# Input terms of two state-space states, made on VectorE from a row that ScalarE puts into PSUM

### What is the reference?

```python
delta = jnp.clip(jax.nn.softplus(dt_raw @ W_dt + b_dt), DT_MIN, DT_MAX)
A = -jnp.exp(A_log)
dA = jnp.exp(delta[..., None] * A)                        # (batch, 1024, 256, 16 states)
dBu = delta[..., None] * u[..., None] * Bm[:, :, None, :] # the input terms
def step(h, inp):
    dA_t, dBu_t, C_t = inp
    h = dA_t * h + dBu_t
    y_t = jnp.einsum('bdn,bn->bd', h, C_t)
    return (h, y_t)
_, y = jax.lax.scan(step, h0, ...)
out = ((y.transpose(1, 0, 2) + u * D) * jax.nn.silu(res)) @ W_out
```

### What does the change do?

For states 6 and 12 of the first half GpSimd makes no terms. ScalarE copies the row of B into PSUM bank 5 two steps ahead, and VectorE multiplies `du` by it just before its `carry`. The ring of B rows, the waits for terms and TensorE's first use of bank 5 are counted accordingly.

```diff
--- before.py
+++ after.py
@@ -288,6 +288,9 @@
         def by_dve(n):
             return n - sum(m < n for m in BY_POOL)
 
+        def terms(k):
+            return k - sum(m < k for m in BY_DVE)
+
         def each(v, n):
             return v.unsqueeze(2).broadcast_to([P, n, BLK])
 
@@ -438,8 +441,10 @@
                     sp.wait_ge(S["b_out"][h], 16)
 
                 old = k - B_RING
-                after(sp, "dBu0_r", old + 1)
-                after(sp, "dBu1_r", old + 1)
+                after(sp, "dBu0_r", terms(old + 1))
+                after(sp, "dBu1_r", terms(old + 1))
+                if old in BY_DVE:
+                    sp.wait_ge(S["b_turn"], BY_DVE.index(old) + 1)
                 sp.dma_start(bs[k % B_RING], b_d[n:n + 1, h * HALF:(h + 1) * HALF].broadcast_to([P, HALF])).then_inc(S["b_in"][k % B_RING], 16)
                 if k - NST in (1, 2, 3, 4, 5):
                     i = k - NST - 1
@@ -539,7 +544,7 @@
 
             for k in range(STEPS):
                 h = k // NST
-                for g in range(2):
+                for g in range(0 if k in BY_DVE else 2):
                     if k % NST == 0:
                         pool.wait_ge(S["du_r"], 2 * h + g + 1)
                     pool.wait_ge(S["b_in"][k % B_RING], 16 * (k // B_RING + 1))
@@ -752,9 +757,18 @@
                 act.wait_ge(S["gt_p"], i + 1)
                 act.activation(hb[:, i, :], bank(2 + i % 2)[:, 0:F], ACT.Silu).then_inc(S["tg_r"], 1)
 
+            def b_row(n):
+
+                act.wait_ge(S["b_in"][n % B_RING], 16 * (n // B_RING + 1))
+                act.wait_ge(S["hb_r"], OWN)
+                after(act, "term_r", 2 * BY_DVE.index(n))
+                act.copy(bank(5), bs[n % B_RING]).then_inc(S["b_turn"], 1)
+
             for k in range(STEPS):
                 for g in range(2):
                     decay(k, g)
+                if k + 2 in BY_DVE:
+                    b_row(k + 2)
                 if k == SILU_AT:
                     for i in range(2):
                         hidden_gate(i)
@@ -1134,6 +1148,7 @@
             pe.wait_ge(S["dl_r"], 4)
             pe.wait_ge(S["du_r"], 4)
             pe.wait_ge(S["grid_r"], 2)
+            pe.wait_ge(S["term_r"], 2 * len(BY_DVE))
             for g in range(2):
                 pe.matmul(bank(2 + g), through_D[:, g, :], u[:, g, HALF:N], start=True, stop=False)
             for n in range(2):
@@ -1432,7 +1447,10 @@
             prefix_sizes()
 
             def terms_ready(k, g):
-                dve.wait_ge(S[("dBu0_r", "dBu1_r")[g]], k + 1)
+                if k in BY_DVE:
+                    dve.wait_ge(S["term_r"], 2 * BY_DVE.index(k) + g + 1)
+                else:
+                    dve.wait_ge(S[("dBu0_r", "dBu1_r")[g]], terms(k) + 1)
                 dve.wait_ge(S["dA_r"], 2 * k + g + 1)
 
             def carry(n, g):
@@ -1478,7 +1496,16 @@
                 rounding(link_q, v, tq)
                 dve.tensor_tensor(v, v, tq, ALU.subtract).then_inc(S["grid_r"], 1)
 
+            def term(n, g):
+
+                dve.wait_ge(S["b_turn"], BY_DVE.index(n) + 1)
+                after(dve, "h_s", 2 * (n - RING) + g + 1)
+                dve.tensor_tensor(dBu[g][n % RING], du[:, g, 0:HALF], bank(5), ALU.mult).then_inc(S["term_r"], 1)
+
             for k in range(NST):
+                if k in BY_DVE:
+                    for g in range(2):
+                        term(k, g)
                 for g in range(2):
                     carry(k, g)
                 if k == RAW_AT:
@@ -1519,6 +1546,7 @@
 WARM = 72
 PACE = (7, 4)
 BY_POOL = (2, 5, 8, 11, 14)
+BY_DVE = (6, 12)
 OUT_AT = (4, 5)
 FFN_WEIGHTS_AT = (0, 1)
 TURN_AT = (2, 3, 4, 5, 6, 7)
@@ -1536,7 +1564,7 @@
     "own_r", "a_neg", "s1_p", "mask_r", "max_r", "nm_hi", "nm_rest", "nm_mid", "nm_lo", "nmT_p", "nmT_r", "mp_in", "s2_p", "p_r", "pv_p", "o_c", "den_r",
     "att_r", "wo_p", "sorted", "xs_in", "xsT_p", "xsT_r", "a_p", "g_p", "sa_r", "h_r", "hid_pad", "hidT_p", "hidT_r", "o_p", "ys_r", "ys_out", "x0_r",
     "xs_pad", "xnT1_p", "xnT1_c", "xnT1_r", "conv_p", "u_r", "dt_p", "z_r", "ex_r", "sp_r", "dl_r", "du_r", "gate_p", "gate_r", "bc_p", "bc_r", "bh_r",
-    "dBu0_r", "dBu1_r", "sfx_r", "sfx_pad", "dA_r", "h_s", "c_out", "hp_r", "cc_p", "hc_r", "y_r", "yg_r", "xq_r", "xqT_p", "xqT_r", "gt_p", "gu_p", "tg_r", "hb_r",
+    "dBu0_r", "dBu1_r", "sfx_r", "sfx_pad", "dA_r", "h_s", "c_out", "hp_r", "b_turn", "term_r", "cc_p", "hc_r", "y_r", "yg_r", "xq_r", "xqT_p", "xqT_r", "gt_p", "gu_p", "tg_r", "hb_r",
     "q_step", "scale_r", "scaled_r", "grid_r", "q_done", "hqT_p", "hqT_r", "dn_p", "ld_p", "fin_r", "o_out",
 )
```

### What did one profiled run look like?

One profiled execution on the slowest core, in us unless ns is written; L12 is line 12 of the kernel. 1 busy time (PEld: TensorE's weight loads), 2 busy tenths in 40 slices (PEclk: granted clock), 3 DMA queues, 4 the chain that ended last, 5 costly groups with the idle time before them and its releaser, 6 DMA issues. The chain is left out here.

```text
span 342.1 us, 5670 instructions; the slowest of 8 cores (332.7 to 342.1 us)
## 1 busy us (share of the span) xinstructions
PE 260.7 (76%) x2006; PEld 164.9 (48%) x2006; DVE 220.9 (65%) x458; ACT 161.6 (47%) x248; POOL 138.2 (40%) x151
## 2 busy tenths in 40 slices
PE   0889737899939999998999898986740328787665
PEld 0446324677717777776767687342410103442213
DVE  3475557995334433336862449647698789889993
ACT  2271237277624444430237645346785774444450
POOL 7300545200000000004433200008999998898990
PEclk9996555699969999999999999999685566999999
DMA  6767851009986311111110000059411796210001
GB/s 177 203 235 129 167 139 51 15 20 303 301 170 134 94 31 33 31 33 48 33 34 28 17 2 3 0 79 197 126 64 35 122 246 158 62 62 0 1 0 31
DMA packets 26019, 30.88 MB, mean 90 GB/s; under 512 B 4736, under 2 KB 18496, under 8 KB 25160
## 3 DMA queue, kind: packets, MB, share of 16 engines
q1 hardware_dynamic: 24552, 28.23, 34.0%
q0 software_dynamic: 1024, 2.10, 1.9%
q10 hardware_dynamic: 416, 0.20, 0.4%
HBM read 24.32 MB, written 6.09 MB: 89 GB/s over the span
## 5 line engine op out<-in xcount | busy, mean ns | idle before, releaser
L536 POOL DMA_INDIRECT x_in<-sorted_y_d,slot x8 | 7.7, 960 | 103.9 <-DMA sorted_y_d<-sres 93.0
L637 ACT ACTIVATE pt<-ps 128x1024 f32<-128x1024 f32 x32 | 32.4, 1024 | 24.7 <-PE ps L899 24.7
L547 POOL TENSOR_TENSOR ks<-du,qs 128x512 f32<-128x512 f32 x32 | 39.6, 1268 | 0.0
L1296 DVE TENSOR_REDUCE negmax<-ps 128x4 f32<-128x768 f32 x32 | 30.0, 955 | 13.6 <-PE ps L881 5.9
L1113 PE MATMUL ps<-w1T,ident 128*128 128x512 f32 x44 | 23.9, 673 | 14.1 <-DVE w1T L1458 14.0
L897 PE MATMUL ps<-mask_k,identb 128*128 128x256 bf16 x128 | 32.0, 284 | 3.0 <-DVE negmax L1296 3.0
L724 ACT ACTIVATE ps<-delta,A_s 128x512 f32<-128x512 f32 x32 | 21.9, 692 | 21.6 <-DVE w1T L1452 21.3
L899 PE MATMUL ps<-qs,ks 76*128 76x128 bf16 x256 | 31.9, 224 | 0.0
L522 POOL DMA_INDIRECT sorted_x_d<-xn,slot x16 | 15.7, 980 | 34.4 <-DVE slot L1261 23.8
L876 PE MATMUL ps<-ks,qs 73*64 73x192 bf16 x256 | 21.3, 309 | 10.6 <-ACT ps L617 5.1
L1364 DVE TENSOR_TENSOR by_turns<-by_turns,ps 128x352 f32<-128x352 f32 x23 | 12.0, 521 | 26.1 <-PE ps L992 25.9
(11 more groups left out here) (275 smaller groups left out, 571.5 us busy)
## 6 DMA issues: line engine op xcount, KB each, us to landing
qs<-b_d SPq DMA_DIRECT2D x32, 256.0 KB, 6.2
w1T<-in_w1T SPq DMA_DIRECT2D x2, 1408.0 KB, 12.2
ks<-k_parts_d SPq DMA_DIRECT2D x36, 72.0 KB
qs<-q_parts_d SPq DMA_DIRECT2D x12, 192.0 KB
sorted_x_d<-zeros SPq DMA_DIRECT2D x1, 1472.0 KB, 8.5
cs<-c_d SPq DMA_DIRECT2D x5, 256.0 KB, 10.6
w2T<-in_w2T SPq DMA_DIRECT2D x2, 512.0 KB, 15.9
sorted_y_d<-u SPq DMA_DIRECT2D x4, 256.0 KB, 2.3
```

What stands on the lines that cost most here:

```text
L547: pool.tensor_tensor(dBu[g][k % RING], du[:, g, h * HALF:(h + 1) * HALF], bs[k % B_RING], ALU.mult).then_inc(S[("dBu0_r", "dBu1_r")[g]], 1)
L637: act.activation(pt[i % 2][:, :, :, :], bank(2 * (i % 2), 2), ACT.Exp, scale=float(DH) ** -0.5).then_inc(S["p_r"], 1)
L1296: dve.tensor_reduce(negmax[:, i, :].rearrange("p (b h) -> p b h", b=2), score_rows(s, i), AX.X, ALU.max, negate=True).then_inc(S["max_r"], 1)
```

### What were the times without the change?

| | before |
|---|---|
| median of 3 runs | 346.49 us (lowest 346.16) |
| profiled execution, its own time | 344.59 us |
| span of the profile (slowest core, 1) | 342.1 us |
| spans of all cores | 332.7 to 342.1 us |
| busy: PE / DVE / ACT / POOL | 260.7 / 220.9 / 161.6 / 138.2 us |
| first half of the states, POOL's terms | 230.4 to 277.7 us |
| second half, VectorE's first scan to last product | 280.1 to 334.2 us |

### What was expected?

VectorE and ScalarE, waiting for each other in turns, were taken to set the pace around the change. 2.3 us added less 0.9 us regained made 1.4 us slower: 347.9 us, 8 times in 10 between 346.3 and 349.4 us.

### Did it help?

New time over old: 1.0087, so slower.

| | before | after |
|---|---|---|
| median of 20 runs each | 346.25 us | 348.74 us |
| ratio, with 95% interval | | 1.0087 (1.0055 to 1.012) |
| profiled execution's own time | 344.59 us | 346.67 us |
| POOL busy (page) | 138.2 us | 133.5 us |
| carry of state 5 to first scan | 20.56 us | 22.75 us |

The account below looks back on a forecast made before the run.

Parts of the forecast that it names:

- each pair of multiplies: VectorE's two multiplies at each of states 6 and 12: 1.28 us, 0.26 to 0.35 hidden waiting for ScalarE, costing about 0.9 us.
- the first copy would be free and the second cost its 0.55 us: ScalarE's PSUM copies: first falls in 3.25 us of spare time; second precedes the exponential VectorE awaits, adding 0.55 us.
- the first half would end 0.9 + 0.55 + 0.9 = 2.3 us later: End of the first half: two pairs of multiplies and the second copy together delay it by 2.3 us.
- GpSimd's relief gives 0.9 us back at the end: Of 4.9 us removed from GpSimd, only 0.9 us returns, at state 14's product, started when its own queue lets it.
- The other side: GpSimd's queue leads the whole second half, absorbing VectorE's delay: up to 4.9 us off, 341.6 us at best, likelier 345.6.

### Why the sum of the cost held and the gain at the end did not come

The main cause of the slowdown: VectorE's four multiplies and one of ScalarE's two copies stand in the chain in which these engines wait for each other, where they add 0.86 + 0.5 + 0.85 = 2.2 us of the 3.0 us (1.9 to 4.2) measured, and the 4.9 us taken off GpSimd give nothing back. (Counted from VectorE's carry of state 5 to its first scan of the second half, the end of the first half, 20.56 us before and 22.75 after; the rest is from there to VectorE's last instruction.) With the added work alone, GpSimd not relieved, the first half is just as long (22.76 us against 22.75) and the rest too (58.57 against 58.58). With GpSimd relieved and nothing added, the rest is 58.55 us, as before the change. The 0.8 us between 2.2 and 3.0 lie within the interval and have no cause that these runs show.

- That each pair of multiplies would cost about 0.9 us: held, 0.86 and 0.85. The reason given was that only 0.26 to 0.35 us of a pair are hidden in VectorE's wait for ScalarE. With the pair at state 10 alone, ahead of a wait of 1.36 us in which ScalarE is at work that does not wait for VectorE, the first half took 20.54 us against 20.56: the cost is the pair less such waits, and can be nothing.
- That the first copy would be free and the second cost its 0.55 us: held. Around the first copy VectorE took 10.99 us from its carry of state 3 to that of state 5, with and without it; the second cost 0.51 us. With the second copy moved one step up into a wait of ScalarE, the first half was 22.24 us instead of 22.75.
- That the first half would end 0.9 + 0.55 + 0.9 = 2.3 us later: held, 2.2 us.
- That GpSimd's relief gives 0.9 us back at the end: this step failed, it gave 0. The argument was that the product of state 14 starts late "when its own queue lets it", hence a shorter queue lets it start earlier. But the queue counts only from GpSimd's last wait for VectorE. Its program has the products of states 2, 5 and 8 between the terms, each waits for VectorE's scan, and from the last of these waits on its work is fixed: a pair of products, six terms, a pair of products, six terms. That takes 19.6 us (before the change from 310.77 to 330.38), VectorE needs 328.25 - 309.37 = 18.9 us for the same states, and so GpSimd falls 0.7 us behind, whatever it had in hand before. The head start ended in one wait, ahead of the product of state 2: 7.20 us instead of 1.08 (4.77 with GpSimd relieved and nothing added; the rest is the later VectorE). With the products placed three steps later in GpSimd's program, it kept its head start, the last product came 0.6 us sooner after its scan, and the stretch from the first scan to the end was 57.98 us instead of 58.56 on three cores. Even then 0.6 us came back and not 0.9.
- The prediction had the fact that decides this: it wrote that earlier products waited for VectorE, and took it as a reason why relief is worthless there, not as the place where it is lost for all that comes after.
- The other side that it named, GpSimd's queue leading the whole second half and giving up to 4.9 us, is refuted: with GpSimd relieved and nothing added, its first and last product were 41.77 us apart, against 41.80 before, and the kernel took 1.0009 times as long (0.9962 to 1.0056).
- 347.9 us were forecast and 348.74 measured. Without the 0.9 us of gain the sum would have been 346.5 + 2.3 = 348.8 us. That this meets the measured time so closely is partly luck, since the 0.8 us without a known cause lie in it and the sum starts from 346.49 where 20 runs gave 346.25. And a gain that was wrong by 0.9 us could not carry the forecast out of a range 3.1 us wide.

On why the row was put into PSUM at all, the traces show one thing. Here are GpSimd and VectorE before the change, where the terms start:

```profile
233.42 2.12 POOL L547 TENSOR_TENSOR w2T<-du,qs 128x512 f32<-128x512 f32 x1 [1.15 <-DVE du L1406]
...
233.26 1.21 DVE L1415 TENSOR_TENSOR_SCAN w1T<-delta 128x511 f32<-128x511 f32 x1
```

A multiply that takes GpSimd 1.26 us otherwise took 2.12 us beside a scan of VectorE that reads both inputs from SBUF. After the change the ones beside VectorE's new multiplies, which read one input from PSUM, took 1.26 to 1.28 us; this is the one beside the multiplies that start at 260.86:

```profile
260.73 1.28 POOL L552 TENSOR_TENSOR w2T<-du,qs 128x512 f32<-128x512 f32 x1
```

By the Trainium skill, GPSIMD Engine Reference, Key points, the two engines share SBUF interfaces and contend when a VectorE instruction has two SBUF inputs; the trace agrees, with 2.12 us beside such an instruction and 1.26 to 1.28 us beside the others. No kernel here had VectorE read the row from SBUF, so what the copy saved was not measured.

### What carries over to other kernels?

Work taken off an engine may be worth nothing ahead of its last wait for another engine: walk back from the late instruction to the last point where the engine stood idle, and count what lies after it. Here 4.9 us taken off ahead of that point gave 0; they gave something, 0.6 us, only once the order was changed so that the wait was gone. Work put on an engine costs its length less the wait that follows, if what the engine then waits for does not itself wait for the delayed work. So among equal places the one to choose is ahead of such a wait: here state 10, with 1.36 us behind it, not states 6 and 12, where the other engine in turn waits for this one and 0.34 us are covered. And where two engines hand work to each other, a small copy ahead of the hand-over counts too: 0.51 us here, against 0.86 us for the two multiplies that it serves.

### What did the runs show of the hardware?

TensorE's granted clock can fall shortly before the end, and in these traces that cost 1.7 us, not much less than the 2.2 us of the change. Stretches of 5 us of the kernel in which VectorE makes the terms of five states (core 5), then of the kernel before (core 1); the columns are the stretch, its length, busy time and instructions of PE, PEld, DVE, ACT and POOL, the granted clock, and the DMA share and rate.

```profile
335.00:340.00 5.00, 3.20 (x8) 0.97 (x7) 5.00 (x5) 3.27 (x4) 4.38 (x4) 0.97 0.00 0
340.00:345.00 5.00, 5.00 (x10) 1.98 (x9) 1.57 (x4) 0.60 (x1) 0.00 (x0) 0.69 0.00 0
```

```profile
330.00:335.00 5.00, 3.22 (x7) 1.35 (x8) 4.23 (x5) 2.90 (x5) 2.86 (x3) 1.00 0.00 0
335.00:340.00 5.00, 3.59 (x20) 2.24 (x18) 2.07 (x3) 0.53 (x1) 0.00 (x0) 1.00 0.00 0
```

With TensorE busy 3.2 of 5 us in the stretch ahead in both, one core went on at 2.4 GHz (1.00) and the other spent part of the next 5 us at 1.2 GHz (a mean of 0.69). There the last matmuls are most of what runs: two of the residual gate, 1.02 us before, took 1.91 us, and four that add up products 3.06 instead of 2.35. The stretch from the first scan to the end is then 60.24 us instead of 58.56. Such a stretch was seen on one to four of the eight cores in four of the six experiments, and on no core before the change or after it, each in one profiled execution, with nearly the same instructions at the end of all. On other cores, which ran at a clock of 0.81 for much or all of the second half, the same stretch took 59.7 to 61.1 us. What sets it off stays open. The times of such a kernel spread by 1% and more from run to run, while before the change and after it, on cores whose clock did not fall in this stretch, it repeats to 0.03 us; so the stretches, and not the times, decided between theories 0.9 us apart.
